# The up product of a two-expert tile, dealt out between parts of the down product before it

## The edit

In the steps where the next tile (q + 1) is a two-half tile, its up product is cut: blocks 0 to 3, then blocks 0 and 1 of the down product of tile q, up blocks 4 and 5, down blocks 2 and 3, up blocks 6 and 7, down blocks 4 to 7. The same matmuls are done. The expert numbers of the tile that the down product belongs to are fetched before the up product; the wait for the transposed rows is done once, at block 0, and the signal of the finished down product at its last block. All other tiles keep their order.

```diff
             def up(i, q, ms=range(KH)):
                 owners = parts_of(i, q)
-                pe.wait_ge(s_gTh, i * 4 + (q + 1))
-                pe.wait_ge(s_gTl, i * 4 + (q + 1))
+                if 0 in ms:
+                    pe.wait_ge(s_gTh, i * 4 + (q + 1))
+                    pe.wait_ge(s_gTl, i * 4 + (q + 1))
...
-            def down(i, q):
-                owners = [e for e, _ in parts_of(i, q)]
-                if not (isinstance(i, int) and i * 4 + q < 1):
+            def down(i, q, ms=range(KH), owners=None):
+                owners = owners or [e for e, _ in parts_of(i, q)]
+                if 0 in ms and not (isinstance(i, int) and i * 4 + q < 1):
 
                     pe.wait_ge(s_yrow, i * 4 + q)
-                for m in range(KH):
+                for m in ms:
...
-                last.then_inc(s_yops, 1)
+                if KH - 1 in ms:
+                    last.then_inc(s_yops, 1)
...
+            def up_of_halves_with_down(i, q):
+                after = divmod(i * 4 + q + 1, 4)
+                owners = [e for e, _ in parts_of(i, q)]
+                up(*after, range(0, 4))
+                down(i, q, range(0, 2), owners)
+                up(*after, range(4, 6))
+                down(i, q, range(2, 4), owners)
+                up(*after, range(6, 8))
+                down(i, q, range(4, 8), owners)
+
             def expert_body(i, first=0):
                 for q in range(first, 4):
...
+                    if isinstance(i, int) and split(0, i * 4 + q + 1):
+                        up_of_halves_with_down(i, q)
+                        continue
```

## The computation

```python
probs = softmax(xn @ router_w.T)
vals, idx = top_k(probs, 2)
for eid in range(8):
    w = sum(where(idx == eid, vals, 0))
    h = gelu(xn @ w1[eid].T)        # 256 -> 1024, the up product
    y = h @ w2[eid].T               # 1024 -> 256, the down product
    out = out + w[:, None] * y
```

## Where the time went without the edit

| | |
|---|---|
| time, median of 3 runs | 918.39 us (915.91 to 920.54) |
| profiled execution, its own time | 911.16 us |
| its span in the profile | 909.3 us |
| TensorE busy | 854.8 us (94%) |
| VectorE / ScalarE / GpSimd busy | 625.9 / 595.8 / 440.7 us |
| chain that ended last, share of TensorE | 64% (line L1158, its matmuls: 59%) |
| TensorE busy in the stretch 600 to 620 us | 19.88 of 20 us, clock 1.00 |
| TensorE busy in the stretch 620 to 640 us | 19.98 of 20 us, clock 1.00 |
| TensorE busy in the stretch 700 to 720 us | 20.00 of 20 us, clock 1.00 |

### Profiler output for the unedited kernel

One profiled execution on the slowest core, in us unless ns is written; L12 is line 12 of the kernel. 1 busy time (PEld: TensorE's weight loads), 2 busy tenths in 40 slices (PEclk: granted clock), 3 DMA queues, 4 the chain that ended last, 5 costly groups with the idle time before them and its releaser, 6 DMA issues.

```text
span 909.3 us, 29514 instructions
## 1 busy us (share of the span) xinstructions
PE 854.8 (94%) x9870; PEld 674.2 (74%) x9871; DVE 625.9 (69%) x1832; ACT 595.8 (66%) x1645; POOL 440.7 (48%) x430
## 2 busy tenths in 40 slices
PE   3799999999999999999988899999999999999995
PEld 2578887788877888778876677777777777777773
DVE  4588898898988989888885675544455554555552
ACT  3488888788888888888765855444446444454551
POOL 2155554767676676776646553322223232323333
PEclk8999999999999999999996999999999999999998
DMA  6022222233232332322232163322233332223323
GB/s 226 2 76 64 81 66 78 85 95 102 87 107 83 96 105 85 106 84 95 91 107 83 56 152 51 53 36 43 42 49 66 53 47 47 47 47 47 47 37 35
DMA packets 50652, 67.14 MB, mean 74 GB/s; under 512 B 6464, under 2 KB 35008, under 8 KB 50528
## 3 DMA queue, kind: packets, MB, share of 16 engines
q1 hardware_dynamic: 36640, 46.46, 17.4%
q0 software_dynamic: 13344, 17.97, 11.5%
q10 hardware_dynamic: 544, 1.05, 0.3%
HBM read 41.84 MB, written 23.61 MB: 72 GB/s over the span
## 4 chain that ended last, share of the span: by engine, by line
PE 64%; POOL 5%; issue 4%; DVE 3%; ACT 3%; DMA 3%; SPq 0%; DVEq 0%; POOLq 0%; ACTq 0%
PE ps L1158 59%; DMA wst<-w 3%; PE ps L1533 2%; PE ps L1247 1%; ACT inverse_levels L789 1%; POOL kscale L616 1%; PE ps L1413 1%; DVE inverse_levels L1800 1%; POOL Ll L679 1%; PE ps L1190 1%; POOL w_s L665 1%; POOL w_lo L665 1%; POOL ors L616 1%; DVE nL L1759 1%; POOL out L769 1%
## 5 line engine op out<-in xcount | busy, mean ns | idle before, releaser
L789 ACT ACTIVATE inverse_levels<-ps 128x512 f16<-128x512 f32 (+1 forms) x324 | 162.6, 518 | 170.7 <-PE ps L1533 142.5
L769 POOL DMA_INDIRECT out<-inverse_levels,yidx x71 | 119.2, 1679 | 252.0 <-DVE inverse_levels L2258 178.7
L1158 PE MATMUL ps<-inverse_levels,w_hi 128*128 128x256 f16 (+1 forms) x1376 | 196.9, 254 | 1.3 <-issue 1.3
L1158 PE MATMUL ps<-inverse_levels,w_lo 128*128 128x256 f16 (+1 forms) x688 | 167.6, 254 | 0.0
L2221 DVE SCALAR_TENSOR_TENSOR KpAT<-kq_wvg,inverse_levels 128x512 f16<-128x512 f32 (+1 forms) x144 | 98.3, 686 | 88.2 <-ACT inverse_levels L789 88.2
L1158 PE MATMUL ps<-w_s,inverse_levels 128*128 x426 | 140.5, 379 | 3.4 <-DVE inverse_levels L2258 2.0
L1158 PEld LDWEIGHTS ps<-inverse_levels,w_hi 128*128 x1376 | 122.3, 98 | 14.9 <-issue 2.3
L1158 PE MATMUL ps<-w_s,KpAT 128*128 x426 | 116.1, 273 | 0.0
L1055 ACT ACTIVATE kq_wvg<-ps 128x512 f32<-128x512 f32 (+1 forms) x144 | 84.9, 590 | 40.2 <-PE ps L1158 35.7
L1800 DVE CAST_PREDICATED inverse_levels<-mask_s,ps 128x256 f16<-128x256 int8 x192 | 82.2, 428 | 15.8 <-PE ps L1158 10.5
L789 ACT ACTIVATE inverse_levels<-kq_wvg 128x512 f16<-128x512 f32 (+1 forms) x144 | 89.8, 624 | 4.5
(11 more groups left out here) (239 smaller groups left out, 1923.5 us busy)
## 6 DMA issues: line engine op xcount, KB each, us to landing
wst<-w SPq DMA_DIRECT2D x58, 256.0 KB, 3.1
inverse_levels<-eye SPq DMA_DIRECT2D x35, 256.0 KB, 2.7
x_s<-x SPq DMA_DIRECT2D x32, 128.0 KB, 2.6
out<-x_s SPq DMA_DIRECT2D x32, 128.0 KB, 1.7
x_s<-routed_rows SPq DMA_DIRECT2D x7, 260.0 KB, 2.7
Lh<-routed_rows SPq DMA_DIRECT2D x7, 260.0 KB, 2.7
Vp<-routed_rows SPq DMA_DIRECT2D x7, 260.0 KB
rowA<-routed_rows SPq DMA_DIRECT2D x7, 260.0 KB, 2.9
```

The source lines that it names most:

```text
L769: pool.indirect_dma_start(out=out, out_offset=bass.IndirectOffsetOnAxis(ap=yidx[:, q, a:a + 1], axis=0), in_=yrow[:, q % 2, a, :], in_offs ...
L789: return act.activation(dst, src, ACT.Copy, scale=scale)
L1158: return pe.matmul(dst, lhsT, rhs, start=start, stop=stop, **kw)
```

## Timing with the edit

About level: a run takes 0.43% less time than it did.

With the change the kernel takes 914.80 us (median of 11 runs, 912.38 to 917.34) against 918.69 us before (11 runs, 915.91 to 921.88). The ratio is 0.9957, 95% interval 0.9938 to 0.9975: 3.9 us, or 0.43%, faster.

A forecast was written before the change was run, and what follows sets the result against it. TensorE was taken to bound the kernel from the expert stage on. At most 8.7 us to win, less 0.3 of waiting and 1.5 of dryness, gave 6.9 us: likeliest 911.5 us, range 908.3 to 916.3.

The forecast's parts named there:

- TensorE bounds this part: From the expert stage on, TensorE is busy 19.9 us or more of every 20; each microsecond saved comes off the end.
- a sequencer running out of backlog: Up product: the sequencer cannot supply narrow matmuls at 56 ns; after some 60 they start 87 ns apart.
- at most 8.7 us can be won: Seven full periods: 85.8 us would become 77.1 with all 96 narrow matmuls at 56 ns.
- the half tile's period loses 0.3 us: Eighth period: 24 matmuls give 1.8 us while VectorE needs 2.07 for the rows, so TensorE waits about 0.3 us.
- dryness of the sequencer: Seven full periods: some dryness may stay, as backlog and refill leave little margin; 1.5 us taken off the gain.
- the forecast 77.1: Time in us forecast for the seven full periods, at 11.0 us each, with all narrow matmuls at 56 ns.
- the 6.9 us of the sum: Whole kernel: forecast gain, 8.7 less 0.3 less 1.5 us, all on the path.
- faster by over 0.5%: Whole kernel: the case that the change makes it more than 0.5% faster, chance 0.73.
- within 0.5%: Whole kernel: the case that its time changes by no more than 0.5%, chance 0.21.
- the range: Whole kernel: forecast time between 908.3 and 916.3 us, likeliest 911.5.
- The way to slower: Seven down products: VectorE late with rows, TensorE waits 2 us each; plus 5 us, 924 us; slower by over 0.5%: 0.06.

## Afterwards

### Why the prediction was right in its way, and twice too large

A period is here TensorE's work for one two-half tile: the transposes, the tile's up product of 96 narrow matmuls (128 columns) and 32 wide ones (512 and 256 columns) for the down product of the tile before it. Seven periods are full; the eighth, of the half tile, has 48 narrow ones.

The measured outcome, 914.80 us against 918.69 (ratio 0.9957), has one main cause with two sides. TensorE's sequencer, which hands it the instructions, could not supply narrow matmuls as fast as TensorE runs them, because the weights' addresses are computed in registers between them; dealing them out between wide ones cured that. But two reads of the expert table, all but free in the old order, now hold TensorE up for 0.8 to 0.9 us in each of the five middle periods (what is called a read here includes the two register steps that follow it). In numbers, for the seven full periods: 85.76 us before, 81.91 with the change, and 76.99 with the change and the reads left out. So 8.8 us could be had, and 4.9 of it are given back to the reads. Of the 8.8 us some 8.1 are the slow narrow matmuls. The other 0.7 us are a wait in the first period: in the old order the read of tile 7's expert number stood right behind 96 narrow matmuls and left TensorE idle for 0.73 us, and the change fetches it earlier.

Point by point:

- That TensorE bounds this part and every microsecond there is one at the end: right. From the end of these periods to the end of the span there are 230.4 us before and 230.5 after.
- That the slow narrow matmuls (the first 59 of a block start 56 ns apart, the rest 87) are a sequencer running out of backlog: right. With the expert numbers of these products as constants, in the old order, all 96 ran at 56 ns, the seven periods took 76.8 us and the kernel 911.77 us, ratio 0.9884 (0.9867 to 0.9900). The Trainium skill, in "TensorE: Matmul & The Clock Gate", section "Back-to-back issue gap", gives about 81 ns for 128 columns as what a stream of pairs of weight load and matmul sustains. By that rule the slow rate would have been TensorE's own, and nothing could have been won by a new order. The measurement decides against it here: 96 such pairs took 5.36 us. Whether the arithmetic between the matmuls or the register address in them is what slows the sequencer, no run parts.
- That at most 8.7 us can be won: right as a number, 8.8 us came when the reads were left out. As a sum it was partly luck. The narrow matmuls of the one period that was read give 1.15 us, 8.1 in seven; the other 0.7 came in because the total of the seven periods, 85.8 us, holds the idle stretch ahead of tile 7's down product, which the prediction did not name.
- That the half tile's period loses 0.3 us, since only 24 narrow matmuls cover VectorE's work on the rows: right, 0.33 us, with a wait of 0.3 us for VectorE's last step on them.
- That dryness of the sequencer would keep 1.5 us of it: the step that failed. It kept 4.8 us (81.91 less the forecast 77.1). The term was mis-sized because the sum priced the sequencer by its matmuls alone. The down product also holds two table reads per tile, and they were in no term; without them there was no dryness worth a term at all, as the seven periods then took 76.99 us. With that term at 4.8 instead of 1.5, the 6.9 us of the sum become 3.6; the trace shows 3.5 and the medians 3.9.
- That "faster by over 0.5%" was the likeliest case, at 0.73: it came out at 0.43%, inside "within 0.5%" (0.21), though clear of noise and within the range. The range held because it was wide enough for a gain half as large as forecast, not because the reads had been seen.
- The way to slower, VectorE late with the rows at each of seven down products: it did not happen. VectorE ended them 2.07 us into the period, as before, and the down product began at 3.12.

Why the two reads cost almost nothing in the old order: there 20 wide matmuls (3.3 us) run between the last narrow one and the reads, and leaving the reads out there changed the seven periods only from 85.76 to 85.35 us. In the new order 24 narrow ones run just ahead. Moving the reads 12 wide matmuls further did not help: the seven periods took 82.10 us, and the 0.92 us turned up in the next block of narrow matmuls. Either place stands where the backlog is thin or about to be used: 4 wide matmuls behind 24 narrow ones, or right ahead of 48. That the sequencer's work over the whole period leaves no room for the reads at any place is inferred. For it speaks that the loss is only 0.2 us in the first period, where the down product is that of a one-expert tile, with half as many register steps between its matmuls, and 0.2 in the last, which has one read in place of two. A place between the two was not tried. That a backlog limited in length stands behind the difference between the orders is inferred from these runs; its length was not measured. An estimate: while the first 59 narrow matmuls run (3.29 us), a sequencer that takes 87 ns for each supplies some 38, so the backlog ahead of the block would be some 21 matmuls, each with its weight load. The Trainium skill, in "TensorE: Matmul & The Clock Gate", section "Architectural detail: the array is 16× 32×32, not 1× 128×128", states a queue of 64 for TensorE. No run here shows that number, and the run-out at about the 60th narrow matmul is not its length, as the sequencer goes on supplying meanwhile; but a run-out at the same matmul, with or without the reads, is what a bounded queue gives.

One thing stays open. With the reads left out the kernel took 909.79 us against 922.23, 12.4 us less, and the periods explain 8.4. The rest would lie in the attention part, which no edit touched and whose length differs by several us between profiled executions; what stands behind the periods takes 230.4 us with and without the reads.

### What to carry to other kernels

A busy TensorE can still be starved: read the distance between matmul starts, and where it grows in a block of narrow matmuls, count what the sequencer has to do for each of them. Mixing narrow with wide matmuls evens that load out, but then the rest of the sequencer's work counts too, table reads included, and what was free under a full backlog has a price. Price each such step before the order is changed, also one that the old order leaves open, as the read right behind the 96 narrow matmuls. The stronger cure is less sequencer work: addresses that need no arithmetic gave the whole gain here without any new order, though in a kernel with fixed experts, which shows the price and is no replacement.

### What the runs showed of the hardware

- Two table reads into TensorE's registers, each with two register steps behind it, cost it 0.8 to 0.9 us where the backlog is thin, and no more than 0.1 us a period (0.4 us in seven, from one execution) in the old order, behind 20 wide matmuls. A single read right behind 96 narrow matmuls with computed addresses left TensorE idle for 0.73 us, and for none when the addresses of those 96 were constant.
- A narrow fp16 matmul (128 x 128) with its own weight load runs every 56 ns when its address is constant or while the backlog lasts, and every 87 ns, the steps between blocks included, when addresses are computed at run time and the backlog is used up.
- The same loss has two faces. As a hole it is idle time put down to "issue"; spread over narrow matmuls it shows as no idle time at all, only as starts further apart.
